# Local attention scores: stacked one-pass products replaced by plain float32 products on 32x32 pieces of the array

## What was changed

The two-part split of queries and keys, the stacks and their DMAs go. The queries of all heads stay in one float32 tile and are masked once per head slot (4 spreads of 128x512 instead of 16). The keys stay in one float32 tile with 32 columns of zeros ahead. Each score product now takes 32 rows (one group) and writes 32 partitions (one head slot): four plain float32 products of 32x32 weights and 64 columns in place of one float32r product of 128x128 weights and 64 columns. The mask product ahead of them stays. The copies and waits of the parts go too, and the ends of the semaphore waits follow.

```diff
-        qpart, kpart = [sb(f"qpart{i}", [P, S], F32R) for i in range(2)], [sb(f"kpart{i}", [P, S], F32R) for i in range(2)]
-        kst = sb("kst", [P, NG, W + S], F32R)
-        qx = [sb(f"qx{g}", [P, NB, HG, W], F32R) for g in range(NG)]
+        k32 = sb("k32", [P, W + S])
+        qx = sb("qx", [P, HG, S])
...
         @block.sync
...
-            stack_parts(0)
-
             sp.wait_ge(routs_zero, 1)
...
-                stack_parts(b + 1)
                 sp.wait_ge(y_ready, b + 1)
...
-            nc.gpsimd.memset(kst[:, :, 0:W].bitcast(F32), 0.0).then_inc(kst_zero, 1)
-            pool.wait_ge(kst_zero, 1)
-            nc.gpsimd.tensor_copy(kst[:, :, 0:W], kst[:, :, 0:W].bitcast(F32)).then_inc(prep_pool, 1)
+            nc.gpsimd.memset(k32[:, 0:W], 0.0).then_inc(prep_pool, 1)
...
-            split_queries(0)
             load_feed_forward()
...
                     evacuate(b + 1, "q", q32[:, :], bank[0][:, :], q_ready)
-                    evacuate(b + 1, "q", qpart[0][:, :], bank[0][:, :], q_ready)
...
-                    evacuate(b + 1, "k", kpart[0][:, :], bank[1][:, :], k_ready)
+                    evacuate(b + 1, "k", k32[:, W:W + S], bank[1][:, :], k_ready)
...
-            def split_keys(b):
-                dve.wait_ge(k_ready, b + 1)
-                nc.vector.tensor_tensor(kpart[1][:, :], bank[1][:, :], kpart[0][:, :].bitcast(F32), ALU.subtract).then_inc(k_split, 1)
-
-            def spread_queries(b, g):
-
-                dve.wait_ge(qst_in[g], STACK * (b + 1))
+            def spread_queries(b):
+
+                dve.wait_ge(q_ready, b + 1)
                 for h in range(HG):
-                    nc.vector.tensor_scalar(qx[g][:, :, h, :], qst[:, g, :].bitcast(F32).rearrange("p (n w) -> p n w", w=W),
-                                            c("hmask")[:, h:h + 1], None, ALU.mult).then_inc(q_spread, 1)
+                    nc.vector.tensor_scalar(qx[:, h, :], q32[:, :], c("hmask")[:, h:h + 1], None, ALU.mult).then_inc(q_spread, 1)
...
                 if nxt:
-                    split_keys(b + 1)
                     spread_latents(b + 1)
+                if first(b + 1):
+                    spread_queries(0)
...
                     residual(b)
                     if nxt:
-                        spread_queries(b + 1, 0)
-                        spread_queries(b + 1, 1)
+                        spread_queries(b + 1)
                     normalise(b, 0, x1, x1, x1_ready)
-                if not first(b + 1):
-                    if nxt:
-                        spread_queries(b + 1, 2)
-                        spread_queries(b + 1, 3)
                     split_x1(b)
...
-                if half == 0:
-                    pe.wait_ge(q_spread, D // HD * b + HG * (g + 1))
-                    pe.wait_ge(kst_in[g], STACK * (b + 1))
+                if j == 0:
+                    pe.wait_ge(q_spread, HG * b + HG)
+                    pe.wait_ge(k_ready, b + 1)
                 nc.tensor.matmul(ps[:, :], onehotb[:, :], wmaskb[:, S * half:S * half + S], start=True, stop=True)
+                rows = slice(W * g, W * g + W)
                 for u in range(UB):
                     n = UB * half + u
-                    last = nc.tensor.matmul(ps[:, 2 * W * u:2 * W * u + 2 * W], qx[g][:, n, :, :].rearrange("p h w -> p (h w)"),
-                                            kst[:, g, W * n:W * n + 2 * W], start=False, stop=True, skip_group_check=True)
+                    for h in range(HG):
+                        last = nc.tensor.matmul(ps[W * h:W * h + W, 2 * W * u:2 * W * u + 2 * W], qx[rows, h, W * n:W * n + W],
+                                                k32[rows, W * n:W * n + 2 * W], start=False, stop=True, skip_group_check=True)
                 last.then_inc(s_full[k % 4], 1)
```

More of the change, by code:

```diff
@@ L47 @@
 NHELD = CONST["wmask"][0]
-PARTS = ((0, 0), (0, 1), (1, 0), (1, 1))
 NLN = NT + 6
 NSC = NT + 2 * NG
-STACK = 16 * len(PARTS)
 LPT = P // CH
@@ L112, in layer @@
         plat = sb("plat", [P, NT, LH, NL])
-        with nc.sbuf_tensor("qst", [P, NG, S], F32R) as qst:
-            pass
         ploc, th, uu = sb("ploc", [P, 2, S]), sb("th", [P, S]), sb("uu", [P, S])
@@ L151, in layer @@
             "pooled", "q_ready", "k_ready", "gq_ready", "vs_ready", "v_ready"))
[L152 to L155, removed]
+        q_spread, gk_ready, gv_ready, t_ready = (sem(n) for n in (
+            "q_spread", "gk_ready", "gv_ready", "t_ready"))
         max_ready, p_ready, pT_ready, plT_ready = (sem(n) for n in ("max_ready", "p_ready", "pT_ready", "plT_ready"))
@@ L181, in _ @@
         def _(sp):
[L182 to L203, removed]
             sp.dma_start(xTs[:, :], xT[0:P, :]).then_inc(xT_in, 16)
@@ L268, in load_feed_forward @@
                 pool.dma_start(s3b[:, :], s3).then_inc(f_in, 16)
[L270 to L277, removed]
             def inv_std(b, n):
@@ L303, in mix_phase @@
             def mix_phase(b, nxt, ff):
-                if nxt:
-                    split_queries(b + 1)
                 if ff:
@@ L567, in scores_phase @@
             def scores_phase(b, ff):
-                if first(b):
-                    spread_queries(b, 0)
                 for k in range(NT, NSC + 3):
@@ L572, in scores_phase @@
                         row_max(b, k)
-                    if first(b) and k in range(NT, NSC - 2, 2):
-                        spread_queries(b, (k - NT) // 2 + 1)
                     if k - 3 >= NT:
@@ L872, in latent_queries @@
             def latent_queries(b):
-                pe.wait_ge(q_ready, 2 * b + 2)
+                pe.wait_ge(q_ready, b + 1)
                 nc.tensor.matmul(bank[0][0:LD, :], wgqs[:, :], xTs[:, :], start=True, stop=True).then_inc(full["gq"], 1)
@@ L877, in latents @@
                 pe.wait_ge(pooled, b + 1)
-                pe.wait_ge(k_split, b + 1)
+                pe.wait_ge(k_ready, b + 1)
                 nc.tensor.matmul(bank[1][0:LD, 0:NL], wgks[:, :], xp[:, :], start=True, stop=True).then_inc(full["gk"], 1)
```

## What the kernel has to compute

```python
Q = (x @ wq).reshape(Bx, Sx, N_HEADS, HEAD_DIM).transpose(0, 2, 1, 3)
K = (x @ wk).reshape(Bx, Sx, N_HEADS, HEAD_DIM).transpose(0, 2, 1, 3)
...
Qb = Q.reshape(Bx, H, nb, W, D)                      # W = 32, nb = 16
Kw = jnp.concatenate([Kp[:, :, :-1], Kp[:, :, 1:]], axis=3)
sc = jnp.einsum('bhnid,bhnjd->bhnij', Qb, Kw) / np.sqrt(D).astype(np.float32)
sc = jnp.where(mask[None, None], sc, -jnp.inf)
p = jax.nn.softmax(sc, axis=-1)
out = jnp.einsum('bhnij,bhnjd->bhnid', p, Vw)
...
x = _layernorm(x + attn(x))
h = silu(w1 x) * (w2 x); h = gelu(h1 h); h = gelu(h2 h)
x = _layernorm(x + w3 h)
```

## Where the time went without the edit

| | before |
|---|---|
| median of 3 runs | 294.92 us (294.12 to 298.65) |
| the profiled execution, its own time | 294.87 us |
| its span in the profile | 293.1 us |
| TensorE, products | 241.2 us busy (82%) |
| TensorE, weight loads | 172.4 us busy (59%) |
| VectorE | 193.6 us busy (66%) |
| ScalarE | 134.2 us busy (46%) |
| GpSimd | 77.4 us busy (26%) |
| mean granted TensorE clock | 0.874 |
| software DMA queue (feed-forward weights) | 2.96 MB |
| stacked copies | 128 of 64 KB |

### One profiled run, no edit

The page is one execution under the profiler, slowest core; times in us unless marked ns, Lnnn a source line. Parts: engine busy times, 40 slices in busy tenths (PEclk is TensorE's granted clock), DMA queues, the critical chain, the costliest instruction groups (busy, mean ns, idle before and its releaser), DMA issues.

```text
span 293.1 us, 4617 instructions
## 1 busy us (share of the span) xinstructions
PE 241.2 (82%) x1673; PEld 172.4 (59%) x1673; DVE 193.6 (66%) x359; ACT 134.2 (46%) x256; POOL 77.4 (26%) x82
## 2 busy tenths in 40 slices
PE   2954889756653999999999999999999889869870
PEld 0324778213431887556788855677986467757660
DVE  1323787798990358975948997698689695275404
ACT  3320557601451257626845772587277342162530
POOL 6540772010200102307206221530343053003101
PEclk9995555779865579999999999999999999997996
DMA  6299530032340000033410202442010000000101
GB/s 152 80 285 276 127 84 0 1 76 71 93 123 4 0 0 2 0 81 85 106 55 5 68 0 57 104 105 56 2 37 0 2 2 0 0 3 0 36 0 36
DMA packets 13538, 16.23 MB, mean 55 GB/s; under 512 B 3120, under 2 KB 7808, under 8 KB 13520
## 3 DMA queue, kind: packets, MB, share of 16 engines
q1 hardware_dynamic: 12672, 13.03, 17.2%
q0 software_dynamic: 848, 2.96, 3.4%
HBM read 6.54 MB, written 1.05 MB: 26 GB/s over the span
## 4 chain that ended last, share of the span: by engine, by line
PE 58%; DVE 21%; SPq 5%; issue 5%; DMA 4%; ACT 4%; POOL 1%; POOLq 0%; ACTq 0%; DVEq 0%
PE bank L750 14%; PE bank L732 10%; PE bank L792 5%; PE bank L782 5%; PE bank L740 5%; DVE rrec L597 5%; DVE rrec L583 5%; SPq L185 3%; PE bank L729 3%; PE bank L808 3%; DMA kst<-kpart 3%; DVE qx L503 2%; PE bank L722 2%; PE bank L840 2%; PE bank L815 2%
## 5 line engine op out<-in xcount | busy, mean ns | idle before, releaser
L297 POOL TENSOR_TENSOR hl<-wraw,hh 128x512 fp32r<-128x512 f32 x24 | 31.7, 1329 | 78.9 <-ACT hh L383 78.9
L732 PE MATMUL bank<-kst,qx 128*128 128x64 f32 x256 | 47.5, 339 | 0.0
L541 DVE TENSOR_REDUCE nmax<-bank 128x8 fp32r<-128x512 f32 (+3 forms) x48 | 29.0, 615 | 27.0 <-PE bank L732 18.6
L732 PEld LDWEIGHTS bank<-kst,qx 128*128 128x128 f32 x256 | 43.7, 242 | 1.9
L750 PE MATMUL bank<-hh,whi 128*128 128x512 f32 x96 | 40.8, 425 | 0.4 <-POOL hl L297 0.3
L750 PE MATMUL bank<-hl,whi 128*128 128x512 f32 x96 | 37.9, 395 | 0.0
L503 DVE TENSOR_SCALAR qx<-qst,cst 128x512 fp32r<-128x512 f32 x64 | 30.9, 552 | 4.1 <-DMA qst<-qpart 4.1
L417 ACT ACTIVATE wraw<-bank,scol 128x512 f32<-128x512 f32 x32 | 21.2, 686 | 25.2 <-PE bank L750 17.3
L345 ACT ACTIVATE ploc<-bank 128x512 f32<-128x512 f32 x32 | 19.1, 596 | 20.6 <-PE bank L740 18.6
L740 PE MATMUL bank<-nmax,identr 128*128 128x512 f32 (+3 forms) x48 | 24.5, 536 | 2.4 <-DVE nmax L541 2.4
L281 POOL TENSOR_TENSOR veps<-var,eps 128x4 f32<-128x4 f32 x8 | 2.2, 274 | 90.1 <-DVE var L529 90.1
(11 more groups left out here) (125 smaller groups left out, 432.3 us busy)
## 6 DMA issues: line engine op xcount, KB each, us to landing
qst<-qpart SPq DMA_DIRECT2D x64, 64.0 KB, 2.0
kst<-kpart SPq DMA_DIRECT2D x64, 64.0 KB, 2.0
xTs<-xT SPq DMA_DIRECT2D x4, 256.0 KB, 3.0
wraw<-h1T POOLq DMA_DIRECT2D x1, 1024.0 KB, 7.5
wraw<-h2T POOLq DMA_DIRECT2D x1, 1024.0 KB, 10.8
xs<-x SPq DMA_DIRECT2D x4, 256.0 KB, 2.9
out<-yo SPq DMA_DIRECT2D x4, 256.0 KB, 2.3
pT<-const SPq DMA_DIRECT2D x1, 512.0 KB, 4.0
```

The lines of the kernel that those rows point to most:

```text
L297: nc.gpsimd.tensor_tensor(hl[n][:, j, :], h32[n][:, j, :], hh[n][:, j, :].bitcast(F32), ALU.subtract).then_inc(hl_ready[n], 1)
L541: nc.vector.tensor_reduce(nmax[:, k, :], ps[:, 0:UB * n].rearrange("p (u n) -> p u n", n=n), AX.X, ALU.max, negate=True).then_inc(max_read ...
L732: last = nc.tensor.matmul(ps[:, 2 * W * u:2 * W * u + 2 * W], qx[g][:, n, :, :].rearrange("p h w -> p (h w)"), kst[:, g, W * n:W * n + 2 * ...
```

## Measured

The kernel now needs 1.9% more time.

The changed kernel takes 305.33 us (median of 10 runs, 298.47 to 310.81) against 294.92 us before (median of 10, 293.67 to 298.71). Executions of one kernel fall into a faster and a slower group here, and the faster ones alone give a ratio of 1.0188, with a 95% interval of 1.0132 to 1.0244. So it is slower, by about 2%. In a second series it took 301.85 us (4 runs) against 295.94 us (13 runs), ratio 1.0233 (1.0144 to 1.0322). A first profile is of an execution of 307.13 us; unless said otherwise, what follows is read from a second one, whose own time is 301.16 us. Nearly all mask products (L667) are missing from its records, so an idle time that stands ahead of the first score product is some 0.3 us too long there.

A forecast was written before the change was run, and what follows sets the result against it. Bound by TensorE from the second batch on, by copies, waits and a low TensorE clock in the first 95 us. Terms -8 -4.7 -1 +4 = -9.7, and another 1 us off for the clock, gave 284 us, range 276 to 291.

The forecast's parts named there:

- The saving ahead of the second batch's scores: First batch's phase ends some 8 us sooner; fewer VectorE spreads before the second batch's scores save 4.7 us.
- The products overlap: Score products on four column quarters overlap like the value products, so 32 per half group cost 0.93 us.
- the 3.4 us of products one after another: Slower outcome: products on the same 32 rows don't overlap, 2.6 us more per half group, near 365 us; slower had chance 0.11.
- The added time per half group: Small score products add 0.12 us per half group: 3 us over 24 later ones, about 4 with half-clock stretches.
- Instruction supply: Milder form of the slower outcome: supply falls behind eight times as many instructions; no size; slower had chance 0.11.
- The clock: Less idling before the second batch's scores may lift TensorE's clock earlier, another 1 us saved.

## Afterwards

### Why the prediction was wrong: savings about right, price of small products too low, stops and a falling clock left out

The prediction was 284 us, faster; the kernel became about 2% slower. What it saved came about; what it cost was forecast as 4 us and is 17.5 us in the profile (11.3 saved, 6.2 us longer in all). The costs are a dearer half group (7.8 us over three batches), stops of TensorE (4.9 us), and half-clock time in the third batch (some 5.7 us); what else differs, stage by stage, is under 1 us each and takes 0.9 us off in all.

**The saving ahead of the second batch's scores: right in size, in part by luck.** Forecast were 8 us in the first batch (no wait for stacked copies, earlier weights) and 4.7 us from twelve fewer spreads of queries on VectorE. Measured were 7.4 and 3.9 us, 11.3 in all. Within the first batch the parts differ from the forecast. The window scores started at 21.6 us and not at 19.5, since the products ahead of them ended 2.2 us later than before (last shift product at 21.24 against 19.05 us). The stage itself made up for it: its clock was 0.64 against 0.53. The feed-forward weights were used from 24.6 us on in this profile (24.4 to 25.2 in all runs), 30.42 us before; the forecast said 24, where its own terms add up to 22.3.

**The products overlap: right.** 32 products of a half group took 1.02 us from their first start to the start of the product behind them (0.93 forecast, from the value products), far from the 3.4 us of products one after another.

**The added time per half group: mis-sized.** The prediction charged 0.12 us, 3 to 4 us over three batches. Measured were 0.33 us (2.10 against 1.77 us between starts at the full clock), or 2.6 us in the fourth batch, which ran at the full clock in both, and 7.8 us over three. Nearly all of it, 0.28 us, lies between the start of the full-size mask product and that of the first small one (0.32 against 0.04 us): the prediction priced the small products and not the passage to them. The Trainium skill, "TensorEngine Tiling (Array Packing)", section "Key Properties", says that a change of tiling mode drains TensorE. The 0.32 us agree, also with 128 rows by 32 columns and with 32 rows by 128. But in the kernel before a full-size plain float32 product began 0.30 us behind a one-pass product of 512 columns, so plain float32 alone may be the reason, and no run parts the two.

**Instruction supply: named and priced at nothing.** "Instruction supply falling behind" stood in the prediction as a milder form of a slower outcome and got no time. TensorE stopped where its loop jumps back: 1.47 and 2.03 us at the third batch's score products, none there before, and 1.43 us in the second batch behind the branch. With the loop written out, and nothing else changed, the stops at the third batch were gone and the kernel took 293.63 us instead of 301.85. With one product of 32 rows by 128 columns in place of four small ones, and the loop kept, the stop behind the jump was gone too. So it takes both, the jump and the many instructions. The Trainium skill, "Runtime: NRT & Kernel Launch", section "Instruction fetch mechanics", says that instructions come in blocks of 16 KiB and that a taken branch outside the loaded ones stalls for a fetch. The trace agrees in the size of the blocks, 0.52 MB in 32 packets (11 packets before), and in the place of the stops; the one load that it shows there, at about 149.0 us, lies between the two stops, so that they are waits for a load is inferred and not seen.

**The clock: the step that failed in its direction.** The prediction expected it to be lifted earlier, a gain of 1 us. Up to the second batch's scores it was higher, as forecast (0.82 against 0.75 in the mix phase). But it fell to the half in the third batch, behind the stops: a mean of 0.77 where it had been 1.00. Half-clock time there is 2 x (1 - 0.77) x 30.0 = 13.8 us, which can cost up to half of that, 6.9 us. The window scores took 10.3 us more than before: 2.6 for the half groups, 2.0 for the stop within, and the remaining 5.7 are left for the clock.

**The main cause** of the outcome is this pair: a stop of TensorE behind the loop's jump back, and a clock that falls with it and stays low for longer while the products use 32 rows of the array. Of the 17.5 us lost from the second batch's window scores on, the third batch and the stop ahead of it are 11.2. Written-out code takes 9.3 of them back in the profile and 8.2 us from the whole time; the 2 us that are left there are the dearer half groups. The part of the rows was shown by running the same number of products over all 128 rows (which gives another result than the reference): 288.52 us, with the granted clock of the first batch's window scores at 1.00 instead of 0.64 and of the third's at 0.93 instead of 0.77, while the stops stood and the fourth batch, at the full clock, took the same time. Both together took 283.23 us, a ratio of 0.9586 to the kernel before. That this is near the forecast 284 us is chance: it is another kernel, and another result.

What stays open: why executions of the changed kernel scatter over 12 us (two profiles differ mostly in the clock of the second batch, 0.65 and 0.75), and what besides rows sets the clock. Full-size one-pass products of the kernel before ran at the half clock for over 30 us in the first batch.

### What to carry to other kernels

Price a change of piece size by the distance from start to start of a whole step, with the full-size products ahead and behind, not by the small products alone. Count TensorE's instructions: where a change multiplies them, look for a loop's jump or a branch just ahead of the dense part, and try writing the loop out first; here one line was worth 8.2 us. And when work is moved forward in time, ask which clock it will run at, and read it from the trace: small pieces on 32 rows fell to half speed in the first batch where the same number on 128 rows did not, and full-size products of the kernel before stayed at half speed behind a wait of 6.3 us.

### What the runs showed of the hardware

- 32x32 pieces did not pull a full clock down while full-size feed-forward products stood between them (1.00 over 22 us with the loop written out). In the first batch, without such products, the clock was 1.00 up to about 27 us, fell with no stop longer than 0.41 us ahead of it, and was full again from about 47 us (0.64 over the stage). With 128 rows it stayed at 1.00 there, through a stop of 1.05 us.
- Full rows alone did not lift a low clock: in the kernel before it fell during a wait of 6.3 us and was 0.53 over the first batch's window scores, with TensorE busy 28.53 of 31.60 us on full-size products.
- With 32x128 products the clock fell while TensorE was busy 2.00 of 2.00 us. The Trainium skill, "TensorE: Matmul & The Clock Gate", section "What's actually happening", ties the clock to how busy the array has been; here the rows in use counted beside busy time.
- Eight plain 32x128 by 64-column products took 1.92 us, 32 of 32x32 with the same arithmetic 1.02 to 1.10 us, and eight one-pass 128x128 products 0.81 us, or 0.99 us by the starts, all at the full clock. Four narrow weights were faster than one wide weight.
- Behind a loop's jump back TensorE stopped for 1.47 and 2.03 us with 3434 product records in the trace and 32 instruction loads, and did not at the same jump with 1673 records and 11 loads or with 1917 and 14. Behind a taken branch it stood still for 4.18 us with 1673 records too.
